# Leaving the unread products out of TensorE's program in a fused attention and expert kernel

## The diff under test

The helper `stay_warm` and all its calls are left out, and with them two waits of TensorE for `exp_done` that stood ahead of its first call in each half.

```diff
-            def stay_warm(ps, n):
-
-
-                for _ in range(n):
-                    pe.matmul(ps[:, :], identh[:, :], wah[:, 0, :, :].rearrange("p k n -> p (k n)"),
-                              start=True, stop=True)
-
...
                         if att:
                             values(b, 0, q, 1)
-                            pe.wait_ge(s["exp_done"], 4 * b + 3)
-                            stay_warm(psST[0], 1)
                         if batch_in(t, bb, 2):
                             turn_xn2(b - 2, 0)
                         if att:
                             values(b, 0, q, 2)
-                            stay_warm(psST[0], 2)
                         if batch_in(t, bb, 2):
                             route(b - 2)
-                        if att:
-                            stay_warm(psST[0], 3)
...
                         if ahead:
                             scores(b + 1, 0, p, 1, False)
-                        if att:
-                            pe.wait_ge(s["exp_done"], 4 * b + 3)
-                            stay_warm(psST[0], 1)
                         if batch_in(t, bb, 2):
                             turn_xn2(b - 2, 1)
                         if att:
                             values(b, 1, q, 2)
-                            stay_warm(psST[0], 2)
                         if batch_in(t, bb, 2):
                             route(b - 2)
-                        if att:
-                            stay_warm(psST[0], 5)
```

## What the kernel has to compute

```python
def xcond(query, key, value, tau, delta, Wq, bq, Wk, bk, Wv, bv, Wo, bo):
    q, k, v = split(query @ Wq.T + bq), split(key @ Wk.T + bk), split(value @ Wv.T + bv)
    scores = einsum('bhqd,bhkd->bhqk', q, k) * tau + delta
    p_attn = softmax(scores / sqrt(DK), axis=-1)
    return merge_heads(einsum('bhqk,bhkd->bhqd', p_attn, v)) @ Wo.T + bo

def ffn(x, W1, b1, W2, b2, Wr, br):
    scores = x @ Wr + br
    top2 = mask_of(top_k(scores, 2))
    w = softmax(where(top2, scores, -inf))
    h = gelu(einsum('td,edp->etp', x, W1) + b1)
    y = einsum('etp,epd->etd', h, W2) + b2
    return einsum('te,etd->td', w, y)

x = x + xcond(layernorm(x), ctx, ctx, tau, side, Wq, bq, Wk, bk, Wv, bv, Wo, bo)
x = x + ffn(layernorm(x), W1, b1, W2, b2, Wr, br)
```

## The kernel as it stood

| | |
|---|---|
| Time, median of 3 runs | 615.15 us (610.77 to 617.29) |
| The profiled execution: its own time, its span | 616.65 us, 614.9 us |
| PE busy | 474.4 us (77%) |
| DVE busy | 358.7 us (58%) |
| ACT busy | 230.0 us (37%) |
| POOL busy | 255.9 us (42%) |
| Products of L1153 | 112, 37.8 us busy |
| Mean granted TensorE clock | 0.863 |

### Its profile

How to read it: one execution, slowest core, us unless ns; L and a number is a source line. 1 busy time by engine, 2 the same in 40 slices (tenths; PEclk the granted TensorE clock), 3 DMA queues, 4 the chain that set the end, 5 groups by cost and what they waited for, 6 DMA issues and landing times.

```text
span 614.9 us, 14010 instructions
## 1 busy us (share of the span) xinstructions
PE 474.4 (77%) x4685; PEld 368.9 (60%) x4686; DVE 358.7 (58%) x687; ACT 230.0 (37%) x464; POOL 255.9 (42%) x268
## 2 busy tenths in 40 slices
PE   2536768686767676777126999999999999999990
PEld 2423445464545454545025888888888888888870
DVE  6216678777878787864762654553564564554430
ACT  2314646464646464542003432332332342342310
POOL 6214536353636363821005254445445445444332
PEclk9756879777979797965556999999999999999996
DMA  4354555555545554501002122223222222223122
GB/s 125 124 160 133 152 149 163 153 158 145 166 146 162 145 163 131 147 18 35 9 1 69 27 42 47 43 43 50 43 43 43 51 43 43 51 43 45 18 27 26
DMA packets 44401, 51.98 MB, mean 85 GB/s; under 512 B 4499, under 2 KB 40843, under 8 KB 44365
## 3 DMA queue, kind: packets, MB, share of 16 engines
q1 hardware_dynamic: 35532, 39.44, 22.6%
q0 software_dynamic: 8832, 12.06, 12.1%
HBM read 34.69 MB, written 16.80 MB: 84 GB/s over the span
## 4 chain that ended last, share of the span: by engine, by line
PE 61%; DVE 21%; DMA 6%; issue 5%; ACT 4%; SPq 1%; POOL 1%; DVEq 0%; ACTq 0%; POOLq 0%
PE bank L1003 26%; PE bank L1295 20%; DVE mx L756 3%; DVE mm L764 3%; ACT PT L582 2%; DVE PT L771 2%; PE bank L1272 2%; PE bank L1153 2%; DVE rs L700 2%; PE bank L1292 2%; PE bank L1085 1%; DMA QK<-q_dram 1%; DMA out_dram<-xn,wr 1%; DMA q_dram<-qkc 1%; PE bank L1090 1%
## 5 line engine op out<-in xcount | busy, mean ns | idle before, releaser
L1295 PE MATMUL bank<-w2h,QK 128*128 x736 | 128.5, 273 | 0.0
L1003 PE MATMUL bank<-xT,w1h 128*128 128x256 f16 x736 | 123.8, 275 | 0.0
L1003 PE MATMUL bank<-xT,w1l 128*128 128x256 f16 x368 | 101.2, 275 | 0.0
L1295 PE MATMUL bank<-w2l,QK 128*128 x368 | 100.3, 273 | 0.0
L669 ACT ACTIVATE PT<-bank,bcols 128x256 f32<-128x256 f32 x184 | 77.1, 470 | 55.3 <-PE bank L1003 55.3
L542 ACT ACTIVATE xT<-bank 128x512 f16<-128x512 f32 x39 | 23.3, 598 | 165.1 <-PE bank L1272 139.0
L1295 PEld LDWEIGHTS bank<-w2h,QK 128*128 128x128 f16 x736 | 71.9, 98 | 13.3
L1003 PEld LDWEIGHTS bank<-xT,w1h 128*128 x736 | 72.7, 99 | 8.8
L984 DVE TENSOR_TENSOR QK<-PT,QK 128x512 f16<-128x512 f32 x92 | 63.7, 692 | 7.6
L982 DVE CAST QK<-PT 128x512 f16<-128x512 f32 x92 | 40.7, 442 | 30.7 <-ACT PT L669 26.5
L771 DVE TENSOR_TENSOR PT<-PT 128x512 f16<-128x512 f32 x48 | 37.4, 779 | 32.4 <-ACT PT L582 32.3
(11 more groups left out here) (178 smaller groups left out, 819.8 us busy)
## 6 DMA issues: line engine op xcount, KB each, us to landing
stage<-in_L_ffn_W_dram SPq DMA_DIRECT2D x32, 512.0 KB, 4.9
k_dram<-qkc SPq DMA_DIRECT2D x24, 128.0 KB
QK<-k_dram SPq DMA_DIRECT2D x16, 192.0 KB
q_dram<-qkc SPq DMA_DIRECT2D x24, 128.0 KB
QK<-q_dram SPq DMA_DIRECT2D x16, 192.0 KB
xn_dram<-xn SPq DMA_DIRECT2D x17, 128.0 KB, 3.6
xin<-in_x_dram SPq DMA_DIRECT2D x8, 256.0 KB, 3.9
cin<-in_ctx_dram SPq DMA_DIRECT2D x8, 256.0 KB, 5.3
```

The source lines that it names most:

```text
L1003: ins = pe.matmul(ps, lhs(a, k), rhs(b_, k), start=first and k == 0 and i == 0, stop=last and k == KT - 1 and i == 2)
L1295: ins = pe.matmul(ps, (hh, hl)[a][p][:, c, i * P:(i + 1) * P], (w2h, w2l)[b_][:, bass.ds(e2 * (FC * D) + c * D, D)], start=False, stop=(c ...
```

## Forecast, written ahead of the run

The prediction took VectorE to pace a half step in the middle of the attention, with TensorE idling 3.08 us for its maxima. It summed 615 + 17 (second halves) + 0 (first halves) - 4 (products on the path) = 628 us, range 613 to 650 us.

## Timing with the edit

New time over old: 1.0146, so slower.

Without the 112 products the kernel takes 622.66 us, the median of 4 runs (621.09 to 625.10), against 613.75 us, also of 4 runs, for the kernel before measured beside it. The ratio is 1.0146, with a 95% interval of 1.0079 to 1.0214: slower, by some 9 us of the medians. The other 2.6 us of the 8.9 us between the medians are not accounted for: the profiled execution of the kernel before took 616.65 us, 2.9 us more than the median. Medians are of all runs and ratios of the fast runs alone, so a ratio need not be the quotient of the two medians beside it.

The account below looks back on a forecast made before the run.

Parts of the forecast that it names:

- the products' own time lies off the path: Mid-attention, the 112 unread products stand ahead of TensorE's 3.08 us idle, cost nothing there, and removing them frees no time.
- second halves would open at 1.2 GHz: Attention second halves: without the products TensorE idles most of the preceding 5 us, so they start at 1.2 GHz.
- they would stay low for longer than the 3.4 us of the slow one before: Attention second halves: TensorE stays at 1.2 GHz longer than 3.4 us, since less work came before.
- a longer low stretch costs more, 2.5 us per second half, +17 us in all: Attention second halves: short low stretch priced 1.23 us, a longer one about 2.5 us, over some seven halves: +17 us.
- first halves lose nothing: Attention first halves: they already pay their low start in the kernel before, so +0.
- 4 us come back where the products stood on the path: Where the clock is low now, products stand on the path; some four halves could give back 1 us each: -4 us.
- The rival, that real work alone holds the clock and the kernel gains, with 607 us: Second halves keep 2.4 GHz; four halves save about 2 us: 607 us. Chance of faster by over 1%: 0.11.

## Afterwards

### Why the prediction was right, and where its sum was off

**The cause.** The kernel became slower (622.66 against 613.75 us, ratio 1.0146 with an interval of 1.0079 to 1.0214) because the work of the unread products kept TensorE at 2.4 GHz across the gaps in which it waits for VectorE. Without them TensorE opens the middle second halves of the attention steps at 1.2 GHz, and such a half takes 16.7 us in place of 15.49 us; the first halves lose less, 0.2 to 0.9 us each. Shown by two runs: with the products kept in place, each narrowed from 512 columns to 16, the kernel took 622.46 us and its second halves 16.72 us, so it is their work and nothing else about them; with only the six products ahead of each second half put back it took 614.86 us and those halves 15.48 us.

**That the products' own time lies off the path: right.** VectorE paces the end of a half. TensorE's idle time there grew from 3.08 to 4.34 us when five products of 1.24 us went, and nothing came earlier.

**That second halves would open at 1.2 GHz: right.** The granted clock was 0.50 at the openings of all middle second halves. That they would stay low for longer than the 3.4 us of the slow one before held clearly in every other one only: one was granted 0.50 over at least its first 5.4 us, the next for about 3.6 us.

**That a longer low stretch costs more, 2.5 us per second half, +17 us in all: this step failed in size.** Measured are 1.25 us per middle half and +6.7 us over seven. Nor were there seven to lose: one of them had run slow before and lost nothing, and two early ones lost 0.69 and 0.95 us. The slow half that the trace before showed (16.72 us, low for 3.4 us) already carried the whole price. What the low clock delays is the chain from the half's opening to the first exponential, which took 2.78 us in place of 1.59 us, 1.19 us more. Past that point VectorE and ScalarE set the pace and TensorE has slack, so two more microseconds at 1.2 GHz are hidden: halves low for 3.4, 3.6 and at least 5.4 us took 16.72, 16.74 and 16.75 us. The prediction scaled the cost with the length of the slow stretch, where it should have asked which work of that stretch somebody waits for.

**That first halves lose nothing: wrong, by 2.2 us.** In the kernel before, the middle ones opened at 2.4 GHz (their first product took 0.23 us), fell to 1.2 GHz some 0.5 us later and came back 7.3 us after the opening. Without the products they open at 1.2 GHz (0.29 us). In every other one the clock comes back only after about 9.4 us, so that the second block of scores is slow too, and these took 15.98 us; in those between it comes back after 7.5 us, and they took 15.42 or 15.45 us, in place of 15.23 or 15.24 us. With only the eight products ahead of the first halves put back, these took 15.21 us where they opened at 2.4 GHz and 15.98 us where they opened at 1.2 GHz, in turn, so those eight alone do not restore them. Why the clock falls ahead of one opening and behind the next wasn't settled.

**That 4 us come back where the products stood on the path: right in kind, 2.7 us in size.** In the last first half the mean granted clock was 0.65 before and 0.50 after, and before the change TensorE had no idle time ahead of its last two openings. The half before the last opening went from 11.56 to 10.43 us, and all behind that opening from 341.98 to 340.43 us. With the products only narrowed, the half took 10.50 us and the rest 339.87 us, so it is their busy time that came back. But the three earlier halves that had run without idle time into the next opening gained nothing: they took 14.87, 15.08 and 11.80 us before and 14.94, 15.98 and 13.10 us after.

The sum in the traces is then +6.7 + 2.2 - 2.7 + 0.1 = +6.3 us, where the prediction had +17 + 0 - 4 = +13 us, and 628 us against 622.66 us measured. That the total came within 5.4 us is in part luck: the second halves were priced 10 us too high, the first halves' 2.2 us were left out, 1.3 us too much was given back, and 2.6 us of the measured difference lie outside the two traces. The rival, that real work alone holds the clock and the kernel gains, with 607 us, is refuted by the second halves at a mean clock of 0.81.

### What to carry to other kernels

An instruction whose result nobody reads can be worth its place: before it is taken out of an engine with a clock gate, look at the granted clock of the stretch behind it. Price a slow stretch by the chain that someone waits for in it (here 1.19 us from opening to first exponential), not by its length; a half that already ran slow in the trace before gives that price directly. And the same reading shows what is left: with 16 products in place of 5 ahead of each first half, the kernel took 609.18 us, faster than before (614.80 us; ratio 0.9876, interval 0.9812 to 0.9940).

### What the hardware showed that was not expected

The number of instructions in TensorE's queue made no difference to its clock. With 14 products in each step narrowed to 16 columns, the same in number and place, the middle second halves were granted 0.81 on average, as with none; with products of 512 columns the three from 157.59 us on were granted 1.00.

The clock of one half depends on more than the gap just ahead of it. With only the six products ahead of the second halves, the first halves, behind an idle time of 4.34 us as in the kernel without any, were granted 0.75 to 0.77 and took 15.28 to 15.56 us; without any, they were granted 0.61 or 0.72 and took up to 15.98 us. In the kernel without products the middle first halves alternate, 15.98 and 15.45 us, from the same program, as the clock comes back 9.4 or 7.5 us after their opening.
